# Input loads divided between two DMA-issuing engines, with the raw expert biases as a separate array

## The edit

Five loads leave the eight that SyncE issues ahead of the split: `early`, `rows`, `w3`, `sw13` and `late` (in this order, `late` now last) are issued by ScalarE ahead of its first activation. SyncE keeps `x` (first tile), `w1` and the rest of `x`, and loads the biases as a 9 KB array of their own in second place. `split_bias` reads that array and waits for it alone.

```diff
-        ("headmask", HEADS), ("bq1", 1), ("bk1", 1), ("bias", 18)]
+        ("headmask", HEADS), ("bq1", 1), ("bk1", 1)]
...
+        bias = sb("bias", [128, 18])
...
         def _(sp):
             sp.dma_start(x[:, 0, :], x_d[0]).then_inc(x0_in, 16)
-            sp.dma_start(early[:], early_d).then_inc(early_in, 16)
-            sp.dma_start(rows[:], rows_d.partition_broadcast(128)).then_inc(rows_in, 16)
-            sp.dma_start(late[:], late_d).then_inc(late_in, 16)
+            sp.dma_start(bias[:], bias_d).then_inc(bias_src, 16)
             sp.dma_start(w1[:], w1_d).then_inc(w13_in, 16)
-            sp.dma_start(w3[:], w3_d).then_inc(w13_in, 16)
-            sp.dma_start(sw13[:], sw13_d).then_inc(w13_in, 16)
             sp.dma_start(x[:, 1:, :], x_d[1:].rearrange("t p d -> p t d")).then_inc(x_in, 16)
 
             sp.wait_ge(bias_split, 5)
...
             def split_bias():
 
-                dve.wait_ge(late_in, 16)
-                nc.vector.tensor_copy(bias_hml[:, 0], l("bias")).then_inc(bias_split, 1)
+                dve.wait_ge(bias_src, 16)
+                nc.vector.tensor_copy(bias_hml[:, 0], bias[:]).then_inc(bias_split, 1)
                 dve.wait_ge(bias_split, 1)
-                nc.vector.tensor_tensor(bias_rest[:, 0], l("bias"), bias_hml[:, 0], ALU.subtract).then_inc(bias_split, 1)
+                nc.vector.tensor_tensor(bias_rest[:, 0], bias[:], bias_hml[:, 0], ALU.subtract).then_inc(bias_split, 1)
...
         @block.scalar
         def _(act):
+            act.dma_start(early[:], early_d).then_inc(early_in, 16)
+            act.dma_start(rows[:], rows_d.partition_broadcast(128)).then_inc(rows_in, 16)
+            act.dma_start(w3[:], w3_d).then_inc(w13_in, 16)
+            act.dma_start(sw13[:], sw13_d).then_inc(w13_in, 16)
+            act.dma_start(late[:], late_d).then_inc(late_in, 16)
 
             act.wait_ge(kv_mm, 1)
```

More of the change, by code:

```diff
@@ L60, with build @@
 LATE_AT, LATE_W = columns(LATE)
-def build(nc, early_d, late_d, x_d, rows_d, w1_d, w3_d, w2_d, sw13_d, sw2_d, b2_d, wd_d, out_d):
+def build(nc, early_d, late_d, x_d, rows_d, bias_d, w1_d, w3_d, w2_d, sw13_d, sw2_d, b2_d, wd_d, out_d):
     ctx = ExitStack()
@@ L182, in build @@
         early_in, late_in, x0_in, x_in, rows_in = (sem(n) for n in ("early_in", "late_in", "x0_in", "x_in", "rows_in"))
-        w13_in, w2_in, wd_in, bias_out, bias_in = (sem(n) for n in ("w13_in", "w2_in", "wd_in", "bias_out", "bias_in"))
+        w13_in, w2_in, wd_in, bias_src, bias_out, bias_in = (
+            sem(n) for n in ("w13_in", "w2_in", "wd_in", "bias_src", "bias_out", "bias_in"))
         stored = sem("stored")
@@ L1763 @@
         "bk1": a["L1_xattn_bk"],
-        "bias": np.concatenate([a["L0_ffn_b1"].reshape(-1), a["L0_ffn_b3"].reshape(-1), a["L0_ffn_sb1"],
-                                a["L0_ffn_sb3"]]).reshape(128, 18),
     }
@@ L1771 @@
         "rows": np.concatenate([a["L0_xattn_bv"], a["L1_xattn_bv"], a["L1_xattn_bo"]]),
+        "bias": np.concatenate([a["L0_ffn_b1"].reshape(-1), a["L0_ffn_b3"].reshape(-1), a["L0_ffn_sb1"],
+                                a["L0_ffn_sb3"]]).reshape(128, 18),
         "w1": a["L0_ffn_w1"].transpose(1, 0, 2).reshape(D, E * INTER),
```

## What the kernel has to compute

```python
x = x + attn0(layernorm(x), ctx)      # one head, q/k width 32, weights sigmoid(q.k / sqrt(32)), v width 128
# top-2 of 8 experts by softmax, plus a shared expert; each expert:
#   h = silu(xt @ W1 + B1) * (xt @ W3 + B3);  y += c[:, None] * (h @ W2 + B2)
x = x + moe0(layernorm(x), gate_w, w1, b1, w2, b2, w3, b3, sw1, sb1, sw2, sb2, sw3, sb3)
x = x + attn1(layernorm(x), ctx)      # 16 heads of 8, softmax over the best 32 of 77 keys, then Wo
x = x + moe1(layernorm(x), w_router, w_gate, w_down)   # top-2 of 8, with a capacity for each expert
```

## Baseline

| | value |
|---|---|
| time, three runs | 278.28 us median, 276.7 to 281.59 |
| span of the profiled execution | 279.4 us |
| PE busy | 245.4 us (88%) |
| DVE busy | 213.2 us (76%) |
| ACT busy | 184.6 us (66%) |
| POOL busy | 149.5 us (54%) |
| chain that ended last | PE 47%, DVE 34%, ACT 8%, POOL 4%, issue 4%, DMA 1% |
| DMA busy, first three of 40 slices | 6, 6, 6 tenths; 0 in every later slice |
| `late`, 534 KB | 6.0 us from issue to landing |
| the 448 KB load of `x` | 8.2 us from issue to landing |
| `w2`, `wd` | 512 KB and 1024 KB, issued at 13.17 and 14.44 us |

### One profiled run, no edit

How to read it: one execution, slowest core, us unless ns; L and a number is a source line. 1 busy time by engine, 2 the same in 40 slices (tenths; PEclk the granted TensorE clock), 3 DMA queues, 4 the chain that set the end, 5 groups by cost and what they waited for, 6 DMA issues and landing times.

```text
span 279.4 us, 5834 instructions
## 1 busy us (share of the span) xinstructions
PE 245.4 (88%) x1125; PEld 158.3 (57%) x1127; DVE 213.2 (76%) x1743; ACT 184.6 (66%) x523; POOL 149.5 (54%) x361
## 2 busy tenths in 40 slices
PE   7697769789989999899999999999999896489972
PEld 2335423565876586338865595569656665259531
DVE  1323389799999999992678999898999999990203
ACT  2164273958947878737728887888678775668273
POOL 2254424456464737763275847783768544456170
PEclk9999995979878999857579999997999998595697
DMA  6660000000000000000000000000000000000000
GB/s 161 232 235 0 0 4 1 2 0 1 2 1 0 4 1 0 5 9 0 2 0 2 9 0 0 0 9 0 0 1 9 5 0 2 9 1 12 0 9 9
DMA packets 3953, 5.18 MB, mean 19 GB/s; under 512 B 716, under 2 KB 3157, under 8 KB 3800
## 3 DMA queue, kind: packets, MB, share of 16 engines
q1 hardware_dynamic: 3928, 4.92, 5.8%
HBM read 4.38 MB, written 0.54 MB: 18 GB/s over the span
## 4 chain that ended last, share of the span: by engine, by line
PE 47%; DVE 34%; ACT 8%; POOL 4%; issue 4%; DMA 1%; DVEq 0%; ACTq 0%; SPq 0%; POOLq 0%
DVE scores L801 17%; DVE topr L797 9%; PE pB L427 6%; PE pO L487 6%; PE R L445 5%; PE R L356 4%; PE R L373 4%; DVE top L797 3%; PE R L466 3%; PE W L476 3%; PE R L406 2%; PE R L379 2%; ACT L1156 1%; PE R L355 1%; POOL lnrs L1433 1%
## 5 line engine op out<-in xcount | busy, mean ns | idle before, releaser
L801 DVE MATCH_REPLACE8 scores<-topr,scores 128x77 f32<-128x77 f32 x384 | 83.0, 225 | 0.0
L797 DVE MAX8 topr<-scores 128x8 f32<-128x77 f32 x384 | 71.2, 227 | 0.1
L1223 ACT ACTIVATE ex<-scores,peak 128x154 f32<-128x154 f32 x128 | 43.2, 415 | 6.9 <-POOL peak L1505 4.3
L487 PEld LDWEIGHTS pO<-v,pT 77*128 77x128 f32 x256 | 34.8, 211 | 2.5 <-issue 2.0
L445 PE MATMUL R<-wd,hidT 128*128 128x512 f32 x64 | 34.9, 674 | 1.2 <-ACT hidT L1189 1.2
L487 PE MATMUL pO<-v,pT 77*128 77x9 f32 (+1 forms) x256 | 34.2, 262 | 0.8 <-ACT pT L1232 0.8
L1514 POOL TENSOR_TENSOR pw<-ex 128x308 f32<-128x308 f32 x32 | 26.6, 834 | 11.6 <-ACT ex L1223 11.4
L801 DVE MATCH_VALUE_LOAD scores<-topr,scores 128x8 f32 x384 | 30.0, 78 | 0.0
L801 DVE MATCH_REPLACE8 scores<-top,scores 128x77 f32<-128x77 f32 x128 | 27.6, 225 | 0.0
L797 DVE MAX8 top<-scores 128x8 f32<-128x77 f32 x128 | 23.6, 226 | 4.4 <-ACT scores L1212 3.5
L1495 POOL TENSOR_TENSOR g<-lin,act 128x512 f32<-128x512 f32 (+1 forms) x21 | 20.8, 997 | 9.6 <-ACT lin L1167 9.5
(11 more groups left out here) (148 smaller groups left out, 454.6 us busy)
## 6 DMA issues: line engine op xcount, KB each, us to landing
w<-w_dram SPq DMA_DIRECT2D x3, 512.0 KB, 6.8
wd<-wd_dram SPq DMA_DIRECT2D x1, 1024.0 KB, 6.7
late<-late_dram SPq DMA_DIRECT2D x1, 534.0 KB, 6.0
out_dram<-xo SPq DMA_DIRECT2D x8, 64.0 KB, 1.5
x<-x_dram SPq DMA_DIRECT2D x1, 448.0 KB, 8.2
early<-early_dram SPq DMA_DIRECT2D x1, 266.0 KB, 3.0
rows<-rows_dram SPq DMA_DIRECT2D x1, 192.0 KB, 4.9
shared_w<-sw_dram SPq DMA_DIRECT2D x1, 128.0 KB, 7.6
```

What stands on the lines that cost most here:

```text
L487: last = nc.tensor.matmul(pv_out[:, g * HG + h, :], pT[g % 2][:, h * P:(h + 1) * P], v1[:, t // PER_BATCH, g * HG + h, :], start=True, sto ...
L797: nc.vector.max((topr if r else top1)[:, h, :], sw[g][:, 1 if r else 0, cols]).then_inc(step, 1)
L801: nc.vector.match_replace(sw[g][:, 1, cols], in_to_replace=(topr if r else top1)[:, h, :], in_values=sw[g][:, 1 if r else 0, cols], imm_va ...
L1223: last = nc.scalar.activation(ex[g % 2][:, :, cols], sw[g][:, :, cols], ACT.Exp, bias=peak[:, g * HG + h:g * HG + h + 1])
```

## Forecast, written ahead of the run

Loads were taken to bound only the first microseconds, and TensorE and VectorE the loop, which the change leaves alone. 278.3 less 0.4 for `early` gave about 277.9 us, range 275.4 to 280.7.

## On the chip

The edit cost 1.6% of the run time.

| | before | changed |
|---|---|---|
| median of four runs | 277.49 us | 281.36 us |
| all four | 278.28, 276.7, 281.59, 274.76 | 281.24, 281.11, 281.51, 281.48 |
| span and mean granted clock of the profiled execution | 279.4 us, 0.879 | 279.4 us, 0.879 |
| PE, DVE, ACT, POOL busy | 245.4, 213.2, 184.6, 149.5 us | 245.7, 213.5, 184.7, 150.0 us |
| `late`, issue to landing | 6.0 us | 9.0 us |

The ratio of the changed kernel to the one before was 1.0161, 95% interval 1.0095 to 1.0226; the two medians give 1.014. The odd line of the table is the third: two profiled executions with equal spans, equal mean clocks and nearly equal busy times, although the medians lie 3.9 us apart.

What follows compares the result with a forecast made beforehand.

Steps and rivals of the forecast that it cites:

- The constants that the first products need (`early`) issued 0.45 us sooner at most, about 0.4 off the chain: Kernel start: ScalarE issues `early` at about 0.74 instead of 1.19 us, at most 0.45 us off the chain, slightly less from sharing.
- ScalarE's five issues cost nothing: Kernel start: five load issues take ScalarE about 2.2 us, 0.43 each, while it has nothing to compute.
- The sooner split of the biases is worth almost nothing, as that wait is off the path: Start: split some 4 us sooner, worth almost nothing; the parts were back when TensorE reached the first bias product at 15.14.
- The large array of later constants (`late`) issued last, all early loads in by 12 to 13 us, ahead of its reader: Start: 2.66 MB ahead of the split in by about 12 to 13 us, before the first product reading `late` at 14.22.
- The feared case: Start: `w2` and `wd`, released sooner, slow `late` to near 16.5 us; TensorE stalls over 2 us, giving about 280.5 us.
- The bulk of the span is the loop [...], and the change leaves it as it is: Loop after the start: DMA is idle, TensorE and VectorE hold the chain, and the change leaves it as it is.
- a lucky pattern: Loop: a lucky pattern of granted clock could give 275.5 us, the opposite of the slow case.
- within 2%: Whole kernel: time within 2% of before, chance 0.90; faster or slower by over 2%, 0.05 each.

## Looking back

### Why the prediction missed

**The main cause.** The change itself moved the time by nothing that these runs can measure. In the two repeated comparisons, with 11 runs of the kernel before in each, the changed kernel was at 277.39 against 276.99 us and at 276.52 against 277.05 us, with ratios of 1.0025 and 1.0061 and intervals that both hold 1. The first measurement, 281.36 against 277.49 us, reflects which pattern of TensorE's granted clock the executions met. All four of its executions of the changed kernel had a mean clock of 0.879 and 281.1 to 281.5 us. The kernel before reached the same 279.4 us of span at the same 0.879 in its profiled execution, with each iteration at the same time to 0.1 us, and 281.08 to 281.3 us at 0.879 in three of 22 further executions; in another profiled one it had 270.6 us at 0.912. The one iteration between 114 and 150 us shows the price: 36.3 us where the clock lies at 0.63 on average from 119 to 147 us, and 26.3 us where it is at 1.00, in either kernel.

**The constants that the first products need (`early`) issued 0.45 us sooner at most, about 0.4 off the chain.** Right in mechanism at the start, too large in the sum. Issued by ScalarE at 0.73 us beside the first tile, this load let its first product start 0.34 us sooner. At the first bias product 0.18 us were left, and 0.07 at 89 us, in two executions whose clock rose and fell at the same times. The end came at the same 0.1 us, so of the 0.4 us in the sum nothing was left.

**ScalarE's five issues cost nothing.** Right, though they took 2.95 us instead of about 2.2, from 0.73 to 3.68 us, the last one 1.06 us instead of 0.43; ScalarE's first activation at 6.04 us waited for TensorE all the same. Its table load moved behind them, to 3.71 us, without harm.

**The sooner split of the biases is worth almost nothing, as that wait is off the path.** Right. It began 2.8 us sooner (not 4), 5.36 against 8.13 us. But the reason was only half seen: the write of the parts, issued 2.5 us sooner, landed at the same 12.8 us, in both kernels about 0.3 us after the 448 KB load of `x` that SyncE had issued ahead of it. So nothing came back sooner that could have been worth something.

**The large array of later constants (`late`) issued last, all early loads in by 12 to 13 us, ahead of its reader.** Right: `late` landed at about 11.6 us and the rest of `x` at 12.5, the reader came at 14.04. The feared case, the weight loads `w2` and `wd` released sooner and slowing `late`, did not arise, since these are issued behind that same write of the bias parts, at 13.19 and 14.46 us. (Its stall, 16.5 less 14.22, would be 2.3 us, which on 277.9 gives 280.2 and not the 280.5 that was given.)

**The step that failed: "The bulk of the span is the loop [...], and the change leaves it as it is", with a range of 275.4 to 280.7 us.** The instructions of the loop stayed, its time did not hold still. What the clock's pattern can add was put at nothing, without a reason: it appeared only as "a lucky pattern" on the fast side, with 275.5 us, and the slow side was left to a stall of TensorE for `late`. In fact one low stretch of the clock made one iteration 10.0 us longer (36.3 against 26.3), the unchanged kernel alone ran from 272.11 to 283.04 us in six repeats, and the three runs known beforehand had reached 281.59, above the range that was given. The measured 281.36 us lay inside the spread of the kernel before and outside the range. That the change stayed within 2%, to which 0.90 was given, held, but the 1.6% of the first measurement owes nothing to the working about the loads.

**What stays open.** Why the changed kernel met the same pattern in all four executions of the first measurement, and spread over 10 us later, is not shown. With the kernel before, 3 of 22 executions met it, so four in a row by independent chance would be rare (an estimate from these counts: below one in a thousand); the executions of one measurement do not look independent. Nor did any run shift the start against the clock by itself. A true effect of some tenths of a per cent either way is not excluded. With five loads moved to ScalarE but the biases left in `late`, the kernel took 279.62 us (ratio 1.0125) and its trace has a real stall of 4.61 us at TensorE, behind a VectorE order that made the values of attention 0 wait for `late`. The stall is shown, and that the changed kernel avoids it by its separate bias array. That the whole time pays for it is not: the kernel before compared with itself was off by as much (0.9875).

### What to carry to other kernels

Before the size of a small effect at the start is worked out, compare the granted clock, slice by slice, in several executions of the unchanged kernel: where TensorE and VectorE are near balance, one stretch of 28 us at a mean clock of 0.63 moved the chain from one to the other and outweighed every load. Check a printed clock of 1.00 at the start against the time that a group of products takes there. A range must hold at least the spread of the kernel before, on both sides. And issuing a small transfer sooner is worth nothing if it lands with a large one issued ahead of it by the same engine, as the write of the bias parts did; ask too what stands behind the wait in the fixed order of the waiting engine.

### What the runs showed of the hardware

The granted clock stood at 1.00 or at 0.50 in whole slices (2.4 and 1.2 GHz), and the values between are slices with a change inside. Up to the first recorded change a page prints 1.00, and that is not what TensorE ran at: in a stretch from 9 to 15 us, printed 1.00, four products took 1.06 us, where the trace records its first rise at 16.4 us, and 0.60 us in an execution whose first rise is at 13.7 us. The same kernel met different patterns: mean clocks of 0.879 and 0.912 gave spans of 279.4 and 270.6 us. Over eight profiled executions of five kernels, with the start counted at half speed, the span rose from 270.6 to 285.1 us as the estimated mean clock fell from 0.903 to 0.847. With a span of 279.4 us the clock fell from 1.00 to 0.50 at about 116 us in the midst of expert products, after 1.35 us of idle time at 112 to 114 us; in the execution of 270.6 us the same idle time was followed by no fall. The Trainium skill, "TensorE: Matmul & The Clock Gate", section "Part 1: The HAM clock gate", says that the gate's window runs free and is not reset when a kernel starts, so that the moment of a transition varies from run to run. The first recorded rise at 13.7 us in one execution of the unchanged kernel and at 4.7 us in another agrees with that; no run here varied the phase alone.

Four times in a row within 0.4 us (281.11 to 281.51) were no sign of a steady kernel: the same kernel gave 273.61 to 285.41 us in twelve later runs. And a 95% interval from such runs can be too narrow, as the comparison of the kernel before with itself (0.9799 to 0.9951) shows.
